# A new order for the woven steps of an attention and feed-forward layer: one bank for the outputs, three for the products

## What was changed

The second product of a round gets a bank of its own (`c`), which was one of the two output banks; both halves of the output projection now share one bank, so each half waits until VectorE has added the one before it (`y_added`). The second half of the projection moves behind place 3, from before the context to after it. Steps with four products use places 0, 1, 3 and 4 instead of 0, 2, 3 and 4. ScalarE's `pair_values` moves from between the two exponentials to both sides of place 3, VectorE's `merge` from before the context to after place 3, ahead of the second `add_y`; codes are fetched earlier in the queue of DMA issues. Output weights are loaded and split one head per step, instead of in pairs, and GpSimd splits the next step's queries and keys at the start of a step. Two of the four staging buffers for results become one. Waits of products on combinations become looser where the third bank allows it. No matmul and no elementwise operation is added or removed; the wait of `split_context` on `y_done` is not touched.

```diff
 SLOTS = 7
-BANK_OF = dict(zip(range(SLOTS), "ababaab"))
+BANK_OF = dict(zip(range(SLOTS), "acabaab"))
 
 C11, C22, C12, C21 = range(4)
 QUADS = ((0, 0), (1, 1), (0, 1), (1, 0))
+
+BUFFER = (0, 0, 1, 2)
...
 PLACED = {}
 for n_ in range(STEPS):
     todo_ = list(range(done_by(n_ - 1), done_by(n_)))
-    PLACED.update(zip([(n_, i_) for i_ in ((0, 2, 3, 4, 1)[:len(todo_)] if len(todo_) < 5 else PLACES)], todo_))
+    PLACED.update(zip([(n_, i_) for i_ in ((0, 1, 3, 4)[:len(todo_)] if len(todo_) < 5 else PLACES)], todo_))
...
-WO_RING = 6
+WO_RING = 7
+
+WO_STEPS = {n_: divmod(n_ + 2, HQ) for n_ in range(2, STEPS - 2)}
+
+FIRST_WO = (5, 11, 17, 23)
...
-                c_sb = sb("c_sb", [P, 4, 512], F32, st)
+                c_sb = sb("c_sb", [P, 3, 512], F32, st)
...
                 probs = [sb(f"probs{n}", [P, 2, NB * P], F32, st) for n in range(2)]
-                wo_raw = sb("wo_raw", [P, 2, D], F32, st)
+                wo_raw = sb("wo_raw", [P, D], F32, st)
                 wo_parts = sb("wo_parts", [P, WO_RING, 2, D], F32R, st)
...
-        W_BANK = dict(a=bank[0], b=bank[1])
+        W_BANK = dict(a=bank[0], b=bank[1], c=bank[7])
         score = pairs_ps[1][:, :, :].rearrange("p b (j s m) -> p (b j) s m", j=2, s=2)
-        CTX, Y = bank[4:6], bank[6:8]
+        CTX, Y = bank[4:6], bank[6]
...
@@ -396,8 +403,6 @@
                 if f > 0:
                     park(f - 1)
                     load_absmax(f)
-                if f + 1 < MID:
-                    load_codes(f + 1)
...
-            def load_wo(gq, half):
-
-                if gq > 0 or half > 0:
-                    sp.wait_ge(wo_lo, HQ * gq + 2 * half)
-                sp.dma_start(wo_raw[:, :, :], w_o[gq % G].rearrange("p (h d) -> p h d", h=HQ)[:, 2 * half:2 * half + 2, :]
-                             ).then_inc(wo_loaded, 16)
+            def load_wo(head):
+
+                if head > 0:
+                    sp.wait_ge(wo_lo, head)
+                g, h = divmod(head % HEADS, HQ)
+                sp.dma_start(wo_raw[:, :], w_o[g, :, h * D:(h + 1) * D]).then_inc(wo_loaded, 16)
...
@@ -565,23 +570,24 @@
                 if p == SLOTS * rounds_of(0) + 6:
                     load_qk(1)
             for n in range(STEPS):
-                if n + 2 < STEPS:
-                    load_qk(n + 2)
                 gq, b = divmod(n, BPT)
                 for place in PLACES:
-                    if place == 0:
+                    if place == 1:
+                        if n in MID_STEPS[:-1]:
+                            load_codes(MID_CHUNK[n] + 1)
+                        if n + 2 < STEPS:
+                            load_qk(n + 2)
+                        if n in WO_STEPS:
+                            load_wo(n + 2)
                         if n in MID_STEPS:
                             mid_chunk(MID_CHUNK[n])
                         elif n == MID_STEPS[-1] + 1:
                             park(MID - 1)
-                    if place == 2 and n + 1 < STEPS:
-                        load_v(n + 1)
+                    if place == 2:
+                        if n + 1 < STEPS:
+                            load_v(n + 1)
                     if (n, place) in PLACED:
                         after(PLACED[n, place])
-                if b == 2 and gq + 1 < 2 * G:
-                    load_wo(gq + 1, 0)
-                if b == 0 and gq > 0:
-                    load_wo(gq, 1)
                 last = n - (G - 1) * BPT - 3
                 if 0 <= last < BPT:
                     store_acc(last)
@@ -640,12 +646,17 @@
 
                 if slot == 0 and r > 0:
                     pe.wait_ge(c21_done, r)
+                if p == 1:
+
+                    pe.wait_ge(v_lo, 2 * TT - 2)
                 if slot == 1 and r > 0:
-                    pe.wait_ge(c_added, 3 * r)
+                    pe.wait_ge(c_added, 3 * (r - 1) + C11 + 1)
                 if slot in (2, 4, 5):
                     pe.wait_ge(s_copied, 3 * r + (2, 4, 5).index(slot) + 1)
-                if slot in (3, 6):
-                    pe.wait_ge(c_added, 3 * r + (3, 6).index(slot) + 1)
+                if slot == 3 and r > 0:
+                    pe.wait_ge(c_added, 3 * (r - 1) + C12 + 1)
+                if slot == 6:
+                    pe.wait_ge(c_added, 3 * r + C22 + 1)
                 to = W_BANK[BANK_OF[slot]]
                 for k in range(2):
                     for n, (s, m) in enumerate(PASSES):
...
@@ -704,12 +715,13 @@
             def project_out(n, tt):
                 gq = n // BPT
                 pe.wait_ge(o_lo, 2 * n + tt + 1)
-                if n > 0:
-                    pe.wait_ge(y_added, 2 * (n - 1) + tt + 1)
+                if n > 0 or tt > 0:
+
+                    pe.wait_ge(y_added, 2 * n + tt)
                 for h in range(HQ):
                     pe.wait_ge(wo_lo, HQ * gq + h + 1)
                     for k, (s, m) in enumerate(PASSES):
-                        mm = nc.tensor.matmul(Y[tt], o_parts[:, s, h, tt * P:(tt + 1) * P],
+                        mm = nc.tensor.matmul(Y, o_parts[:, s, h, tt * P:(tt + 1) * P],
                                               wo_parts[:, (HQ * gq + h) % WO_RING, m, :], start=(h == 0 and k == 0),
                                               stop=(h == HQ - 1 and k == 2))
                 mm.then_inc(y_done, 1)
@@ -747,15 +759,15 @@
                     project_out(n - 2, 0)
                 placed(1)
                 if busy(n):
-                    if 0 <= n - 2:
-                        project_out(n - 2, 1)
                     if 0 <= n - 1:
                         context(n - 1)
                     placed(2)
                     scores(n + 1, 0)
                     placed(3)
+                    if 0 <= n - 2:
+                        project_out(n - 2, 1)
+                    placed(4)
                     turn_probs(n)
-                    placed(4)
                 else:
                     if n - 1 < STEPS:
...
@@ -898,11 +910,12 @@
                 if f < MID and MID_STEPS[f] > max(SWITCH_STEPS):
 
                     act.wait_ge(xc_lo, 3 * SLOTS)
-                for k in range(8):
+                for k in range(first, end):
                     base, slope = code_lines()[k]
                     pair = nc.scalar.activation(ck.buffer("pair")[:, k, :], ck.buffer("bits")[:, 0, :], ACT.Copy,
                                                 bias=base, scale=slope)
-                pair.then_inc(pairs_ready, 1)
+                if end == 8:
+                    pair.then_inc(pairs_ready, 1)
 
             def split_qk(n):
 
...
                 head = HQ * gq + h
-                act.wait_ge(wo_loaded, 32 * gq + 16 * (h // 2) + 16)
+                act.wait_ge(wo_loaded, 16 * head + 16)
                 if head >= WO_RING:
                     act.wait_ge(y_done, 2 * BPT * ((head - WO_RING) // HQ + 1))
-                copy(wo_parts[:, head % WO_RING, HI, :], wo_raw[:, h % 2, :]).then_inc(wo_hi, 1)
+                copy(wo_parts[:, head % WO_RING, HI, :], wo_raw[:, :]).then_inc(wo_hi, 1)
 
             def exps(n, c):
...
@@ -992,22 +1005,23 @@
                 if n < STEPS:
                     exps(n, 0)
                 placed(0)
-                if n in MID_STEPS:
-                    pair_values(MID_CHUNK[n])
-                    if MID_CHUNK[n] + 1 < MID:
-                        pack(MID_CHUNK[n] + 1)
                 if n < STEPS:
                     exps(n, 1)
                 placed(1)
                 if 0 <= n - 1 < STEPS:
                     split_context(n - 1, range(2) if busy(n) else range(1))
                 placed(2)
-                if n < STEPS and b == 1 and gq > 0:
-                    split_wo(gq, 2)
-                    split_wo(gq, 3)
+                if n in MID_STEPS:
+                    pair_values(MID_CHUNK[n], 0, 4)
+                placed(3)
+                if n in MID_STEPS:
+                    pair_values(MID_CHUNK[n], 4, 8)
+                    if MID_CHUNK[n] + 1 < MID:
+                        pack(MID_CHUNK[n] + 1)
+                if n in WO_STEPS:
+                    split_wo(*WO_STEPS[n])
                 if n + 2 < STEPS:
                     split_qk(n + 2)
-                placed(3)
                 if n == STEPS - 1:
                     std(0)
                 if n >= STEPS:
@@ -1015,11 +1029,7 @@
                         split_x1(t)
                 if n - 1 < STEPS and not busy(n):
                     split_context(n - 1, range(1, 2))
-                if n < STEPS and b == 3 and gq + 1 < 2 * G:
-                    split_wo(gq + 1, 0)
                 placed(4)
-                if n < STEPS and b == 0 and gq > 0:
-                    split_wo(gq, 1)
             std(1)
 
             def ffn(s):
...
@@ -1095,21 +1105,25 @@
             def combine(r, quad, kept, copies):
 
                 dve.wait_ge(s_copied, 3 * r + copies)
-                if r > 0:
-                    dve.wait_ge(c_stored[quad], 16 * r)
```

(70 more changed lines are left out.)

## The computation

```python
q = (x @ wq.T).reshape(B, N, 32, 128).transpose(0, 2, 1, 3)      # k, v: 8 heads
o = softmax(mask(q @ k.T * 128 ** -0.5)) @ v                     # window of 64, causal
x = layernorm(x + o.reshape(B, N, 4096) @ wo.T)
Wg, Wu, Wd = (NF4_CODE[codes] * absmax for codes, absmax in (gate, up, down))
x = layernorm(x + (silu(x @ Wg.T) * (x @ Wu.T)) @ Wd.T)
```

## The kernel as it stood

| | |
|---|---|
| median of 3 runs | 1725.18 us (1721.2 to 1725.37) |
| profiled execution, its own time | 1714.17 us |
| its span in the trace | 1712.2 us |
| TensorE matmul, busy | 1595.2 us (93%) |
| VectorE, busy | 1154.9 us (67%) |
| ScalarE, busy | 1001.9 us (59%) |
| GpSimd, busy | 989.9 us (58%) |
| TensorE, 250 to 400 us | 138.74 us of 150 busy, mean granted clock 0.97 |
| TensorE, 600 to 800 us | 180.54 us of 200 busy, mean granted clock 0.97 |
| TensorE, 1500 to 1700 us | 198.28 us of 200 busy, mean granted clock 1.00 |

### Profiler output for the unedited kernel

How to read it: one execution, slowest core, us unless ns; L and a number is a source line. 1 busy time by engine, 2 the same in 40 slices (tenths; PEclk the granted TensorE clock), 3 DMA queues, 4 the chain that set the end, 5 groups by cost and what they waited for, 6 DMA issues and landing times.

```text
span 1712.2 us, 25826 instructions
## 1 busy us (share of the span) xinstructions
PE 1595.2 (93%) x7792; PEld 1330.7 (78%) x7792; DVE 1154.9 (67%) x2731; ACT 1001.9 (59%) x2952; POOL 989.9 (58%) x1038
## 2 busy tenths in 40 slices
PE   8988998999899998989989989899999999999996
PEld 6877787777788787768777878788787778788885
DVE  5524766677677877767766766767867677677535
ACT  4435766667676766667666766666455454554312
POOL 2257666676586776558666767656045555465414
PEclk9999999999999999989999999999999999999999
DMA  8876444545456555555445544446132332423302
GB/s 305 302 268 203 148 152 143 158 147 160 137 161 198 189 151 163 181 174 177 143 156 159 157 136 145 151 129 225 38 127 85 124 123 96 147 83 131 114 1 98
DMA packets 169561, 260.51 MB, mean 152 GB/s; under 512 B 15056, under 2 KB 131920, under 8 KB 169424
## 3 DMA queue, kind: packets, MB, share of 16 engines
q1 hardware_dynamic: 169424, 258.86, 47.0%
HBM read 169.67 MB, written 89.13 MB: 151 GB/s over the span
## 4 chain that ended last, share of the span: by engine, by line
PE 42%; POOL 15%; DMA 11%; DVE 10%; ACT 10%; issue 7%; SPq 4%; DVEq 0%; ACTq 0%; POOLq 0%
PE ps L652 11%; PE ps L788 8%; PE ps L712 8%; DMA code_sb_mid<-codes 5%; PE ps L807 4%; PE ps L632 4%; POOL q_parts L1360 3%; DMA code_sb_late<-codes 3%; ACT pair_value_late L903 3%; ACT probs L929 2%; PE ps L700 2%; SPq L387 2%; PE ps L687 2%; POOL wo_parts L1360 2%; POOL hid L1360 2%
## 5 line engine op out<-in xcount | busy, mean ns | idle before, releaser
L652 PE MATMUL ps<-xc,wc 128*128 128x512 f32 x1680 | 454.5, 409 | 36.1 <-DVE c_sb L1067 17.4
L652 PEld LDWEIGHTS ps<-xc,wc 128*128 128x128 f32 x1680 | 307.2, 194 | 100.8 <-issue 38.1
L712 PE MATMUL ps<-wo_parts,o_parts 128*128 128x512 f32 x1536 | 365.6, 391 | 0.0
L712 PEld LDWEIGHTS ps<-wo_parts,o_parts 128*128 128x128 f32 x1536 | 287.3, 188 | 59.9
L788 PE MATMUL ps<-x_parts,ffn_w 128*128 128x512 f32 x1344 | 309.6, 390 | 0.0
L1360 POOL TENSOR_TENSOR probs<-probs,row_inv 128x512 f32<-128x512 f32 x128 | 135.4, 1058 | 275.7 <-DVE row_inv L1161 275.7
L788 PEld LDWEIGHTS ps<-x_parts,ffn_w 128*128 128x128 f32 x1344 | 252.3, 188 | 52.1
L1360 POOL TENSOR_TENSOR hid<-hid_f,hid 128x512 fp32r<-128x512 f32 x56 | 102.0, 1842 | 251.3 <-ACT hid L818 251.3
L929 ACT ACTIVATE probs<-probs,neg_max 128x128 f32<-128x128 f32 x512 | 198.6, 395 | 27.3 <-DVE neg_max L1155 27.3
L1067 DVE TENSOR_TENSOR acc<-ps,acc 128x512 f32<-128x512 f32 x240 | 158.3, 681 | 51.1 <-PE ps L712 37.7
L903 ACT ACTIVATE pair_value_late<-code_bits_late 128x256 f32<-128x256 uint8 x392 | 125.5, 404 | 89.8 <-POOL w_split_late L1360 79.7
(11 more groups left out here) (81 smaller groups left out, 2606.7 us busy)
## 6 DMA issues: line engine op xcount, KB each, us to landing
qk_scr<-c_sb SPq DMA_DIRECT2D x160, 256.0 KB, 2.9
qk_raw<-qk_scr SPq DMA_DIRECT2D x64, 640.0 KB, 4.5
v_parts<-v_scr SPq DMA_DIRECT2D x192, 128.0 KB, 2.6
ffn_w<-ffn_parts SPq DMA_DIRECT2D x21, 1024.0 KB, 8.8
w_raw<-w_units SPq DMA_DIRECT2D x40, 512.0 KB, 4.8
v_scr<-v_stage SPq DMA_DIRECT2D x32, 512.0 KB, 4.7
wo_raw<-w_o SPq DMA_DIRECT2D x32, 512.0 KB, 4.8
ffn_parts<-w_split_late SPq DMA_DIRECT2D x49, 256.0 KB, 2.7
```

Of the source, the lines that this page charges most:

```text
L652: mm = nc.tensor.matmul(to, wc[:, slot, s, k, :], xc[:, slot, m, k, :], start=(slot in (0, 1, 3) and k == 0 and n == 0), stop=(k == 1 and ...
L712: mm = nc.tensor.matmul(Y[tt], o_parts[:, s, h, tt * P:(tt + 1) * P], wo_parts[:, (HQ * gq + h) % WO_RING, m, :], start=(h == 0 and k == 0 ...
```

## Timing with the edit

New time over old: 1.0894, so slower.

The changed kernel takes 1874.91 us (median of 4 runs, 1874.45 to 1876.96) against 1723.19 us before: ratio 1.0894, 95% interval 1.0851 to 1.0937. It is 152 us slower.

What follows compares the result with a forecast made beforehand. The prediction took TensorE, about 92% busy, to bound the steps. New waits of 130 us less 75 us of old ones made it about 50 us slower: 1775 us, range 1690 to 1830; slower 0.69, faster 0.25, same 0.06.

Steps and rivals of the forecast that it cites:

- The mechanism: ScalarE's copy of the second context half waits for the later second output half, holding ScalarE and VectorE 2.8 us.
- The gain: Over the steps, nearly all old waits of products and transposes go, about 75 us.
- The mis-sized term: Products needing a copy or combination from the place before: some 0.5 us more per step on average.
- The missing term: TensorE's busy time: the forecast summed only waits and gave no size for a change in it.
- The term for the output bank: Next projection half waits for the single output bank: 2 us in two of three steps, 1.3 on average.
- that for the maximum: The softmax maximum, also held, costs about 0.5 us in most steps.
- the strongest rival: Follow-up experiments' other candidate for main cause: the output projection's wait for its single bank, 58.5 us; no chance given.
- The queue after the hold: Expansion steps: copy 0.6, activations 2.6, product copies about 1.5, merge 2.7 and the addition, some 7.5 us.
- The sum: 2.3 us x 57 steps = 130 us of new waits, less 75: about 50 us slower.
- The strongest way to the other side: Held engines catch up, new waits stay under 15 us, old waits go: about 1665 us; chance of faster 0.25.

## Review

### Why the prediction had the direction right and the size wrong

The main cause of the slowdown is one wait that the change did not touch but made binding. The second half of the output projection moved behind the context of the next step, while ScalarE's copy of that context's second half still had to wait until the projection had read the one buffer, from its old place early in ScalarE's list. Each engine runs its list in order, so ScalarE stood still 57 times for 284.3 us in all (4.5 us before the change), the hold, and VectorE behind it for 281.1 us. Moving that copy and VectorE's low part to where the projection half ends, with TensorE's order and the banks left as changed, brought the kernel from 1874.9 to 1729.9 us, 145 of the 152 us.

- **The mechanism was right.** The prediction said that ScalarE and VectorE would be held until the second half ends and that expansion, maximum, combinations and the addition would run too late. The trace shows that order, and the hold appears again, 230.3 us of it, when TensorE's new order is put on the old kernel with its two output banks (1888.5 us in one run).
- **The gain was about right, counted gross.** The prediction gave back 75 us: nearly all old waits of the transposes and the products. The transposes' wait for the low context part fell from 38.9 to 8.9 us. The products' old waits, 35.7 us, can't be told from the new ones in the trace; here they count as gone, and all that products wait after the change counts as new.
- **The mis-sized term, and the step that failed: products.** The prediction put 0.5 us a step, 28.5 us in all, on products that need a copy or a combination from the place before. Measured were 55.9 us on VectorE's combinations and 41.2 us on ScalarE's copies, 97.1 / 57 = 1.7 us a step. In one step of the trace a product one place after the hold waited 4.27 us, for the whole queue ahead of its combination and not for a share of it.
- **The missing term, put at nothing without a reason: TensorE's busy time.** The prediction counted waits only. The busy time rose from 1595.2 to 1648.5 us, 53.3 us for the same matmuls, as the mean granted clock fell from 0.983 to 0.961. The clock stood at 0.50 for 59.5 us of the span before and 147.7 us after, and TensorE was busy for 44.4 and 124.2 us of that: 79.8 us more at half the clock are about 40 us more time. The cause of the other 13 us was not isolated; an estimate is that they come from the stops: TensorE stops 159 times for a wait instead of 75, and each of the 84 further stops adds the part of one matmul that otherwise overlaps with its neighbour, 389 ns for a single one less the 237 ns that one costs in a row. With the hold removed the busy time was 1598.9 us and the clock 0.985. About a third of the loss of 162.7 us in the span was thus no wait at all.
- **The term for the output bank was a little high, that for the maximum right.** 2 us in two of three steps were expected for the bank, 1.3 us a step; measured 58.5 / 57 = 1.0. That it came near is in part luck. The queue after the hold was priced at 7.5 us, though its terms with the addition (0.7 us) add up to 8.1, and the merge in it, priced at 2.7 us, took 106.0 / 28 = 3.8. On the other side TensorE itself came late: in one step it was at the bank 10.3 us after the hold, not 5.3. For the maximum 0.5 us was expected, and 31.1 / 57 = 0.55 measured. Moving the addition ahead of the merge cut the bank's wait to 4.5 us but gave only 24 us, so the strongest rival, the single output bank, was not the main cause.
- **The sum.** New waits: output bank 58.5, products 97.1, maximum 31.1, together 187 us where the prediction had 130. Old waits gone: transposes 38.9 - 8.9, products 35.7, maximum 8.4, together 74 us where it had 75. That leaves 112.6 us, beside 109.4 us more idle time measured; with 53.3 us of busy time it is 166, against 162.7 in the span. The prediction had 130 - 75, about 50 us.
- **The strongest way to the other side**, in the prediction, was that the held engines have slack enough to catch up. They had it on average (VectorE 63% and ScalarE 53% busy), but not in time: the same work, released at once after a hold, came too late for the next product.

With both the copy and the addition moved, the kernel takes 1710.2 us, ratio 0.9938, a little less than before the change. So the third product bank and the spread places do no net harm once the lists fit them; on the old lists the places alone had cost 2% (1755.1 us).

### What to carry to other kernels

When a block of the busiest engine moves later, look for every buffer that it reads and for who refills it: a wait for "has been read" that was always satisfied becomes a hold, and on an in-order list it holds everything behind it. Move the refill in its list together with the reader (here two moved items were worth 145 us), and free a single bank ahead of long work that does not need it. When pricing waits of TensorE, add what they do to its busy time: here 53 us on top of 109, about 40 of it from the lower clock.

### What the runs showed of the hardware

- **The clock after a wait.** A projection matmul took 387, 389 and 767 ns (minimum, median, maximum) in the kernel after, 387, 390 and 482 in the kernel before. A product that began after 4.27 us without a matmul took 2.90 us, at a granted clock of 0.50, and the next one 1.60 us, at 1.00. These are the two levels of the granted clock, 1.2 and 2.4 GHz. With more waits (159 instead of 75) the lower one was granted in 31 stretches of the span instead of 13. The Trainium skill (TensorE: Matmul & The Clock Gate, "What's actually happening") describes a gate that passes half of the pulses after the array has been idle; 767 / 389 = 1.97 agrees with it.
- **Predicated copies beside GpSimd.** The same copy of 512 values per partition took 788 ns on average before the change and 1611 after, where GpSimd's split of the output weights came to run beside it (in one step GpSimd from 867.98 to 869.62 us, the three copies of the merge from 867.20 to 870.71). By form in the kernel after (busy us, mean ns, idle before):

```profile
L1149 DVE COPY_PREDICATED pair_value_mid<-code_bits_mid,pair_value_mid 128x512 f32<-128x512 uint8 x35 | 56.4, 1611 | 1.2
L1149 DVE COPY_PREDICATED pair_value_mid<-code_bits_mid,pair_value_mid 128x1024 f32<-128x1024 uint8 x35 | 48.7, 1391 | 4.6 <-ACT pair_value_mid L915 3.8
```

  The larger form is as fast as before (1395 ns before), and with the copy of the context moved later it was that form that grew, to 2352 ns. Which of the two began first tells them apart in these traces. Of the 512-value copies, the 31 of 35 before the change with no GpSimd instruction beside them took 743 ns on average; the 32 of 35 after it that began while the split ran took 1647 to 1676. The 1024-value copies that the split joined later were hardly slower: 28 of them took 1354 ns on average, against 1336 with nothing beside them. The Trainium skill (SBUF — State Buffer, "Who interferes with whom") says that a VectorE instruction with two SBUF inputs contends with a GpSimd instruction that reads SBUF, and that the order of issue decides which of the two is blocked. These durations agree with that, though no run here took the GpSimd work away.
